# A fused cross-attention and mixture-of-experts block on one core: attention runs ahead, the feed-forward lags three steps, the second norm moves to ScalarE

## The edit

- The first statistics (mean and variance of x) are taken in three batches of 4, 6 and 6 tiles at the beginning, with two batched inverse roots, instead of tile by tile in every step. The load of x is in three parts accordingly; the second is issued on SyncE's queue ahead of the feed-forward weights.
- The masked keys of tile 0 are made on VectorE. The transposed probabilities of tiles 0 and 1 go to the gate and up banks, so that the next tile's scores don't wait for them.
- In a step, gate and up now belong to tile s-3 (before s-2), and the products to s-4. The step is a loop for s = 4 to 12; what comes before and after it is written out for each engine.
- The second norm (x2ln) is computed on ScalarE as rstd*x + shift, where GpSimd makes shift = -mean*rstd; before, VectorE did it.
- For tile 15, the last router arithmetic and half of the weighing move from GpSimd to VectorE, and up is computed ahead of gate.
- The store of tile 0 is issued behind the context load of tile 7, and later stores alternate with context loads.

The removed step functions are in the code above; the diff is cut to the new functions and orders.

```diff
+        batches = [slice(0, 4), slice(4, 10), slice(10, n_tiles)]
+        roots = [slice(0, 4), slice(4, n_tiles)]
...
+        AHEAD = 2
+
+        def pT_bank(t, c):
+            return (ps_g, ps_u)[c][:, :] if t < AHEAD else s_banks[c]
...
+            eng.dma_start(x_all[:, batches[i], :], x_tiles[:, batches[i], :]).then_inc(x_in[i], 16)
...
             sp.dma_start(ca[:], consts_a).then_inc(consts_in[0], 16)
             sp.dma_start(cb[:], consts_b).then_inc(consts_in[1], 16)
+            load_x(sp, 1)
...
+            for t in range(2, 8):
+                load_context(sp, t)
+            for t in range(8, n_tiles):
+                store(t - 8)
+                load_context(sp, t)
+            for t in range(n_tiles - 8, n_tiles):
+                store(t)
...
+            def second_norm(t):
+                act.wait_ge(x2T_ready, t)
+                act.wait_ge(shift2_ready, t + 1)
+                act.activation(x2ln[:], x_all[:, t, :], ACT.Identity, scale=rstd2[:, t:t + 1],
+                               bias=shift2[:, t:t + 1]).then_inc(x2ln_ready, 1)
...
+            copy_keys(0); copy_queries(0); gate_factors(); copy_values(0); copy_keys(1); copy_queries(1)
+            copy_values(1); exponentials(0, 0); exponentials(0, 1); copy_probs(0, 0); copy_keys(2); round_weights(0)
+            copy_queries(2); copy_probs(0, 1); round_weights(1); exponentials(1, 0); exponentials(1, 1)
+            copy_values(2); copy_probs(1, 0); copy_probs(1, 1); copy_keys(3); exponentials(2, 0); exponentials(2, 1)
+            copy_probs(2, 0); copy_queries(3); second_norm(0); copy_probs(2, 1); copy_second_norm(0); copy_values(3)
+            tanh(0, 0); exponentials(3, 0); exponentials(3, 1); copy_keys(4); copy_queries(4); copy_probs(3, 0)
+            tanh(0, 1); second_norm(1); copy_probs(3, 1); top_ratio(0); copy_values(4)
+            for s in range(4, 13):
+                copy_second_norm(s - 3)
+                copy_keys(s + 1)
+                exponentials(s, 0)
+                tanh(s - 3, 0)
+                exponentials(s, 1)
+                copy_queries(s + 1)
+                copy_products(s - 4, 0)
+                copy_products(s - 4, 1)
+                copy_probs(s, 0)
+                copy_probs(s, 1)
+                top_ratio(s - 3)
+                tanh(s - 3, 1)
+                second_norm(s - 2)
+                copy_values(s + 1)
...
+            copy_second_norm(14); tanh(14, 0); copy_products(12, 0); copy_products(12, 1); top_ratio(14)
+            tanh(14, 1); second_norm(15); copy_products(13, 0); copy_second_norm(15); copy_products(13, 1)
+            top_ratio(15); tanh(15, 0); copy_products(14, 0); tanh(15, 1); copy_products(14, 1)
+            copy_products(15, 0); copy_products(15, 1)
...
+            def first_inverse_roots(i):
+                tiles = roots[i]
+                count = tiles.stop - tiles.start
+                pool.wait_ge(mv1_ready, 1 + 2 * i)
+                pool.tensor_tensor(ve1[:, tiles], mv1[:, tiles, 1], pows[:, 2:3].broadcast_to([P, count]), ALU.add) \
+                    .then_inc(ve1_done, 1)
+                pool.wait_ge(ve1_done, i + 1)
+                pool.tensor_tensor(rstd1[:, tiles], ve1[:, tiles], pows[:, 0:1].broadcast_to([P, count]), ALU.pow) \
+                    .then_inc(rstd1_ready, 1)
...
             def second_inverse_root(t):
...
+                pool.wait_ge(mv2_ready, t + 1)
+                pool.tensor_tensor(ve2[:, t:t + 1], mv2[:, t, 1:2], pows[:, 2:3], ALU.add).then_inc(ve2_done, 1)
+                pool.wait_ge(ve2_done, t + 1)
+                pool.tensor_tensor(rstd2[:, t:t + 1], ve2[:, t:t + 1], pows[:, 0:1], ALU.pow).then_inc(rstd2_done, 1)
+                pool.wait_ge(rstd2_done, t + 1)
+                pool.tensor_scalar(shift2[:, t:t + 1], mv2[:, t, 0:1], rstd2[:, t:t + 1], pows[:, 1:2],
+                                   ALU.mult, ALU.mult).then_inc(shift2_ready, 1)
...
+            first_inverse_roots(0); masked_keys(pool, 1); masked_keys(pool, 2); split_weights(0); split_weights(1)
+            masked_keys(pool, 3); second_inverse_root(0); first_inverse_roots(1); second_inverse_root(1)
+            masked_keys(pool, 4); top_share(0)
+            for s in range(4, 13):
+                top_picks(s - 4)
+                router_weights(s - 4)
+                weigh(pool, s - 4, 0)
+                weigh(pool, s - 4, 1)
+                second_inverse_root(s - 2)
+                masked_keys(pool, s + 1)
+                top_share(s - 3)
+            second_inverse_root(11); top_picks(9); router_weights(9); weigh(pool, 9, 0); weigh(pool, 9, 1)
...
+            second_inverse_root(15); top_picks(14); router_weights(14); weigh(pool, 14, 0); weigh(pool, 14, 1)
+            weigh(pool, 15, 1)
...
+            def first_stats(i):
+                dve.wait_ge(x_in[i], 16)
+                for t in range(batches[i].start, batches[i].stop):
+                    stats = dve.bn_stats(st1[:, t, :], x_all[:, t, :])
+                stats.then_inc(st1_done, 1)
+                dve.wait_ge(st1_done, i + 1)
+                for t in range(batches[i].start, batches[i].stop):
+                    mean = dve.bn_aggr(mv1[:, t, :], st1[:, t, :])
+                mean.then_inc(mv1_ready, 1)
...
-            def second_norm(t, k):
-                dve.wait_ge(rstd2_ready, t + 1)
-                dve.tensor_scalar(x2ln[:], tile_of(x_all, t), mv2[:, 0:1], rstd2[:, 0:1], ALU.subtract, ALU.mult) \
-                   .then_inc(x2ln_ready, 1)
...
+            def last_denominator(t):
+                dve.wait_ge(hw_ready[1], t)
+                dve.wait_ge(e21_ready, t + 1)
+                dve.tensor_tensor(den2[:], e21[:], pows[:, 3:4], ALU.add).then_inc(den2_done, 1)
+
+            def last_share(t):
+                dve.wait_ge(den2_done, t + 1)
+                dve.reciprocal(top_p[:, 0:1], den2[:]).then_inc(p1_done, 1)
+                dve.tensor_copy(top_atf[:], top_at[:])
+
+            def last_second_share(t):
+                dve.wait_ge(p1_done, t + 1)
+                dve.tensor_tensor(top_p[:, 1:2], e21[:], top_p[:, 0:1], ALU.mult).then_inc(p2_done, 1)
+
+            def last_picks(t):
+                dve.wait_ge(p2_done, t + 1)
+                for i in range(2):
+                    pick_i = dve.tensor_scalar(pick[:, i, :], iota, top_atf[:, i:i + 1], top_p[:, i:i + 1],
+                                               ALU.is_equal, ALU.mult)
+                pick_i.then_inc(picked, 1)
+
+            def last_weights(t):
+                dve.wait_ge(picked, t + 1)
+                dve.tensor_tensor(rw[:, 0:EXPERTS], pick[:, 0, :], pick[:, 1, :], ALU.add).then_inc(rw_done, 1)
...
+            masked_keys(dve, 0)
+            first_stats(0)
+            maximum(0); shift(0, 0); shift(0, 1); first_stats(1); maximum(1); shift(1, 0); shift(1, 1)
+            inverse_denominators(0); attention_output(0); maximum(2); first_residual(0); shift(2, 0)
+            second_stats(0); shift(2, 1); second_mean(0); inverse_denominators(1); first_stats(2)
+            second_norm_rest(0); attention_output(1); maximum(3); first_residual(1); shift(3, 0); second_stats(1)
+            shift(3, 1); gated(0, 0); second_mean(1); inverse_denominators(2); router_logits(0); attention_output(2)
+            gated_up(0, 0); router_max(0); gated(0, 1); first_residual(2); router_index(0); second_stats(2)
+            gated_up(0, 1); second_mean(2)
+            for s in range(4, 13):
+                if s >= 5:
+                    second_residual(s - 5)
+                maximum(s)
+                second_norm_rest(s - 3)
+                shift(s, 0)
+                shift(s, 1)
+                inverse_denominators(s - 1)
+                attention_output(s - 1)
+                router_logits(s - 3)
+                gated(s - 3, 0)
+                router_max(s - 3)
+                gated_up(s - 3, 0)
+                first_residual(s - 1)
+                router_index(s - 3)
+                second_stats(s - 1)
+                gated(s - 3, 1)
+                second_mean(s - 1)
+                gated_up(s - 3, 1)
...
+            first_residual(15); second_stats(15); second_mean(15); gated_up(14, 0); gated(14, 1); router_index(14)
+            second_residual(12); gated_up(14, 1); second_norm_rest(15); router_logits(15); router_max(15)
+            router_index(15); gated(15, 0); last_denominator(15); gated_up(15, 0); last_share(15)
+            second_residual(13); gated(15, 1); last_second_share(15); gated_up(15, 1); last_picks(15)
+            last_weights(15); weigh(dve, 15, 0); second_residual(14); second_residual(15)
...
+            projections(0); pe.wait_ge(consts_in[1], 16); keep_warm(6, ps_o); scores(0); projections(1)
+            keep_warm(4, ps_o); projections(2); probs_transposed(0, 0); scores(1); probs_transposed(0, 1)
+            keep_warm(3, ps_o); weighted_values(0); scores(2); probs_transposed(1, 0); probs_transposed(1, 1)
```

(129 more changed lines are left out.)

339 lines of the change are left out of this document (115 added, 224 removed).

## The computation

```python
# attention: 16 heads of 8 features; keys and values come from ctx
q = layernorm(x) @ w_q.T ; k = ctx @ w_k.T ; v = ctx @ w_v.T
a = softmax(q k^T / sqrt(8)) v
x = x + tanh(g_xattn) * (a @ w_o.T)
# feed-forward: 8 experts of 64 features, the best 2 per token, and a shared expert of 128
y = layernorm(x)
top_v, top_i = top_k(y @ Wr + expert_bias, 2) ; rw = scatter(softmax(top_v))
h = silu(y @ Wg) * (y @ Wu)
out = x + tanh(g_ffn) * (sum_e rw_e * (h_e @ Wd_e) + (silu(y @ Sg) * (y @ Su)) @ Sd)
```

## Baseline

| | before |
|---|---|
| time, median of 3 runs (lowest, highest) | 148.95 us (148.46, 149.34) |
| profiled execution: time, span | 148.23 us, 146.5 us |
| granted TensorE clock, mean | 1.00 of full speed |
| busy: TensorE, VectorE, ScalarE, GpSimd | 135.1, 119.5, 86.2, 97.8 us |
| row_max of tiles 0, 4, 13, 15 starts at | 10.49, 37.75, 106.04, 121.15 us |
| busy from 61.60 to 68.80 us (7.20 us): TensorE, VectorE, ScalarE, GpSimd | 7.20, 6.88, 4.77, 5.49 us |
| busy from 139.00 to 146.50 us (7.50 us): the same | 3.42, 1.30, 0.84, 2.71 us |

### One profiled run, no edit

The page is one execution under the profiler, slowest core; times in us unless marked ns, Lnnn a source line. Parts: engine busy times, 40 slices in busy tenths (PEclk is TensorE's granted clock), DMA queues, the critical chain, the costliest instruction groups (busy, mean ns, idle before and its releaser), DMA issues.

```text
span 146.5 us, 4722 instructions
## 1 busy us (share of the span) xinstructions
PE 135.1 (92%) x1800; PEld 115.7 (79%) x1800; DVE 119.5 (82%) x338; ACT 86.2 (59%) x262; POOL 97.8 (67%) x235
## 2 busy tenths in 40 slices
PE   7939899999999999999999999999999999997953
PEld 7929697679797979798989797988888887885733
DVE  4036478999999999999999999999999989977520
ACT  2316584939393939494857575766757584633510
POOL 1062756297969696969696877878695956467670
DMA  5981011010101010010101020201000000000000
GB/s 137 278 359 45 4 36 39 2 40 4 56 4 44 10 40 18 22 36 21 37 24 37 3 57 0 60 0 58 0 18 7 18 0 22 0 22 0 18 18 18
DMA packets 5493, 5.91 MB, mean 40 GB/s; under 512 B 608, under 2 KB 4832, under 8 KB 5472
## 3 DMA queue, kind: packets, MB, share of 16 engines
q1 hardware_dynamic: 4896, 4.31, 9.7%
q10 hardware_dynamic: 576, 1.31, 2.8%
HBM read 4.57 MB, written 1.05 MB: 38 GB/s over the span
## 4 chain that ended last, share of the span: by engine, by line
ACT 39%; DVE 39%; issue 6%; POOL 5%; PE 5%; DMA 4%; ACTq 0%; DVEq 0%; POOLq 0%
ACT probs L301 14%; DVE row_max L467 13%; ACT pT L305 9%; DVE probs L474 7%; ACT hT L321 6%; ACT th L313 6%; DVE sg L535 5%; DMA x_all<-x 4%; DVE x2ln L508 3%; DVE x_all L549 2%; DVE x2l L513 2%; ACT e L317 2%; DVE hu L544 2%; DVE mv L463 2%; ACT qT L281 1%
## 5 line engine op out<-in xcount | busy, mean ns | idle before, releaser
L301 ACT ACTIVATE probs<-probs,rstd 128x512 f32<-128x512 f32 x32 | 22.8, 720 | 14.6 <-DVE probs L474 14.6
L467 DVE TENSOR_REDUCE row_max<-ps_s 128x16 f32<-128x1024 f32 x16 | 19.5, 1219 | 5.4 <-PE ps_s L620 5.4
L222 POOL TENSOR_TENSOR hw<-hu,rw 128x384 f32<-128x384 f32 (+1 forms) x32 | 22.5, 725 | 1.3
L702 PE MATMUL ps_o<-we,hT 128*128 128x128 f32 x160 | 20.5, 275 | 0.2 <-ACT hT L321 0.2
L474 DVE TENSOR_TENSOR probs<-ps_s,row_max 128x512 f32<-128x512 f32 x32 | 20.5, 682 | 0.1
L628 PE MATMUL ps_s<-cb,probs 128*128 128x128 f32 x128 | 19.9, 278 | 0.1
L390 POOL TENSOR_TENSOR rstd<-ve,pows 128x1 f32<-128x1 f32 x32 | 17.9, 559 | 2.5
L702 PEld LDWEIGHTS ps_o<-we,hT 128*128 128x128 f32 x160 | 19.2, 191 | 0.4 <-issue 0.4
L305 ACT COPY pT<-ps_s 128x512 f32<-128x512 f32 x32 | 19.2, 604 | 0.3 <-PE ps_s L628 0.2
L309 ACT CAST x2h<-ps_g 128x128 fp32r<-128x128 f32 x16 | 4.3, 267 | 25.0 <-PE ps_g L665 25.0
L396 POOL TENSOR_TENSOR km<-kT,ca 128x512 f32<-128x512 f32 x16 | 16.7, 1042 | 2.6 <-ACT kT L278 2.6
(11 more groups left out here) (70 smaller groups left out, 318.7 us busy)
## 6 DMA issues: line engine op xcount, KB each, us to landing
ctx<-ctx_x SPq DMA_DIRECT2D x14, 128.0 KB, 2.2
out<-x_all SPq DMA_DIRECT2D x16, 64.0 KB, 1.5
x_all<-x ACTq DMA_DIRECT2D x1, 768.0 KB, 10.0
we<-w_ffn SPq DMA_DIRECT2D x1, 576.0 KB, 9.9
we<-w_ffn SPq DMA_DIRECT2D x1, 388.0 KB, 6.9
ca<-consts_a SPq DMA_DIRECT2D x1, 258.0 KB, 3.2
ctx<-ctx_x ACTq DMA_DIRECT2D x2, 128.0 KB, 5.5
x_all<-x ACTq DMA_DIRECT2D x1, 256.0 KB, 5.9
```

The lines of the kernel that those rows point to most:

```text
L222: eng.tensor_tensor(hw[:, part[f]].rearrange("p (e f) -> p e f", f=FE), hu[:, part[f]].rearrange("p (e f) -> p e f", f=FE), rw[:, e0:e1].r ...
L301: act.activation(half, half, ACT.Exp, scale=rstd1[:, bass.ds(t, 1)]).then_inc(probs_ready[c], 1)
L467: dve.tensor_reduce(row_max[:].rearrange("p (q h) -> p q h", h=4), ps_s[:, :, 0:4 * SEQ].rearrange("p q (h k) -> p q h k", k=SEQ), AX.X, A ...
L702: mm = pe.matmul(Y2, hT[:, c, :], we[:, E_D + P * c:E_D + P * (c + 1)], start=(c == 0), stop=(c == CHUNKS - 1))
```

## Forecast, written ahead of the run

The prediction took a repeating 7.59 us step, and a beginning and ending where engines wait on one another, as setting the time. Gains of 4 us (beginning) and 1 us (steps), ending about even, sum to 5 us: 143.8 us, range 140.0 to 147.3.

## Timing with the edit

New time over old: 0.9751, so faster.

The changed kernel took 145.19 us (median of 4 runs, 145.03 to 145.64) beside 149.04 us before (4 runs, 148.46 to 149.34): a ratio of 0.9751, 95% interval [0.9713, 0.9788]. The profiled execution took 145.17 us with a span of 143.4 us, 3.1 us less than before.

What follows compares the result with a forecast made beforehand.

Steps and rivals of the forecast that it cites:

- The beginning: Up to tile 4's row_max: VectorE's summed operations end near 33.7 instead of 37.75, 4 us earlier.
- The steps: Nine repeating steps: work leaving VectorE lies beside TensorE's work, so only 0.1 us saved in each, 1 us.
- The ending: From tile 13's row_max: 28.5 us to the last second statistics, then 12.2, against 26.6 and 13.8: about the same.
- The way to the other side: New 0.3 us wait per step, beginning gains only 1 us, extra tile costs 3 us: 153.6 us; slower given 0.09.

Runs made afterwards that it cites:

- the early start alone: Kernel before with x in three loads, first statistics in three batches and tile 0's masked keys on VectorE, all else unchanged: 148.35 us, ratio 0.9945.
- the lag of three with every step alike: Changed kernel with its loop body used for every step, tiles 0 and 1's probabilities in the score banks, last router on GpSimd: 152.32 us, ratio 1.0207.

## Review

### Why the prediction was right, and which of its terms were mis-sized

The forecast was 143.8 us, 5 us less than before: 4 us from the beginning, 1 us from nine shorter steps, and an ending that gives and takes about the same. (These terms make 143.95 us; with the steps at their exact 0.9 us and the 0.3 us that the ending's own figures add, 144.35.) Measured were 145.19 us, 3.85 us less. The direction and the range held, and the beginning is where the gain is. But the beginning was forecast 3.25 us too small and the loss in the ending 4.0 us too small; that they cancelled, and left the forecast 1.4 us off, is luck.

**Main cause.** The beginning is shorter by more than the ending is longer: row_max of tile 4 starts at 30.41 us instead of 37.66, 7.25 us earlier, and the ending returns 4.30 us of it. The 7.25 us have three parts. The first 2.57 us are won up to the first row_max: tile 0's masked keys stood behind the inverse root on GpSimd and started at 8.52 us there; on VectorE they start at 6.12. About 0.65 us of this is chance: a run with the same early start, in which TensorE's first matmuls got faster at 5.44 us, as they did in the kernel before at 5.46, had its first row_max at 8.57 instead of 7.92. The next 2.0 to 2.5 us are the idle gate and up banks, which take the transposed probabilities of the first two tiles, so that the next scores don't wait for the copies: with these banks given up it took 24.49 us from tile 0 to tile 4 instead of 22.49 (22.01 in a run with the same beginning and a first row_max as late), and the loss falls between tiles 1 and 2 (6.07 us instead of 4.01). The remaining 2.2 to 2.7 us of that way are the rest of the change, above all the longer lag and the written orders, which the runs don't divide; the early start alone took 27.63 us there.

No part carries the net gain alone. With the banks alone given up the kernel took 149.81 us, 1.0106 [1.0036, 1.0176] of the kernel before, and nothing was left of the gain (in its profiled execution 1.3 of the 3.2 us lost lie in a later first row_max and not in the banks). The early start alone made the kernel before 148.35 us (0.9945; 146.99 in the one run at full clock), and the lag of three with every step alike made 152.32 us (1.0207).

**The steps: right in kind, 1 us forecast, 0.15 us measured.** The forecast said that the work taken from VectorE lies beside TensorE's up, down and scores and so saves almost nothing, 0.1 us a step. The usual step went from 7.59 to 7.55 us, and the nine together from 68.29 to 68.14, since the first and the last now took 7.61 and 7.71 us. With the second norm put back on VectorE from tile 2 on, the step was again 7.55 us and the kernel took 144.70 us; VectorE's wait for tanh in eight steps fell from 4.4 to 2.5 us instead. Taking work from an engine that is 95% busy (6.88 of 7.20 us) gave next to nothing: the changed kernel's steps are TensorE's queue, and the kernel before, whose chain ran through VectorE and ScalarE, kept a step of 7.58 us when 0.45 us of statistics were taken from VectorE alone. By occupation TensorE looked full in both kernels (7.20 of 7.20 us; 60.35 of 60.40 after); its weight loads filled 52.76 of 60.40 us. The Trainium skill, "Trainium Kernel Development and Optimization", Performance Expectations, calls matmul busy time a bad metric for how close a kernel is to its roofline, since matmuls are pipelined, and names the weight loads' busy share among the good ones. No run here tests that; what showed the limit of the step were the order of the queue and the waits at the step's end.

**The beginning: 4 us forecast, 7.25 us measured.** The sum of VectorE's operations put row_max of tile 4 near 33.7; it came at 30.41. Before the change only single statistics could be read (0.27 and 0.18 us), and these make 7.2 us for 16 tiles; in batches they took 4.71 us (six tiles 1.25 and 0.51 us), which is 2.5 of the 3.3 us. The sum also counted no waits and did not ask what removes them. In the changed kernel the 2.1 us that VectorE waits before tile 4 happen to be offset by its operations, most of which start about 0.1 us before the one ahead has ended. Without the banks row_max of tile 4 came at 33.74 us, the forecast's own figure, but with 3.9 us of VectorE's waits for scores in it, against 1.6 us with the banks.

**The ending: 0.3 us forecast, 4.3 us measured.** The step of the prediction that failed is "the ending gives and takes about the same". It had two halves.
First, fitting the extra feed-forward tile in was to take 1.9 us and took 3.3 us up to the last tile's second statistics. A lag of three run to the end in equal steps took 45.77 us from row_max of tile 13, against 40.55 with a lag of two: one step of feed-forward alone, 5.2 us. The written ending brought this to 44.85 us, 0.9 us better and no more. The forecast counted 25.8 us of VectorE's operations and a tenth for waits. The operations were right: VectorE was busy for 24.80 of the 30.04 us. The waits were wrong: 5.2 us instead of 2.7 (before, 2.2 of 26.71 us). The longest were for the high part of the second norm from ScalarE (1.4 us) and for GpSimd's router weights (1.2 us).
Second, the last stretch was to shrink from 13.8 to 12.2 us and grew to 14.81. These rows of the changed kernel's timeline show where:

```profile
130.54 0.49 ACT L318 ACTIVATE x2ln<-x_all,shift,rstd 128x128 f32<-128x128 f32 x1 [1.28 <-POOL shift L409]
...
133.19 0.17 DVE L513 TENSOR_TENSOR logits<-ps_u,cb 128x8 f32<-128x8 f32 x1 [1.02 <-PE ps_u L707]
...
134.84 0.15 DVE L540 TENSOR_TENSOR den<-e,pows 128x1 f32<-128x1 f32 x1
...
136.68 0.42 DVE L533 TENSOR_TENSOR hu<-sg,ps_u 128x256 f32<-128x256 f32 x1
...
137.73 0.56 DVE L219 TENSOR_TENSOR hw<-hu,rw 128x384 f32<-128x384 f32 x1
```

The second norm now waits for GpSimd's shift as well: from the second statistics to the low part x2l it takes 3.28 us (128.59 to 131.87) instead of 2.57; with the norm put back on VectorE from tile 2 on it took 2.71. And the router of the last tile did not get faster on VectorE: from the logits to the first weighing it takes 4.54 us (133.19 to 137.73) instead of 3.68 on GpSimd in the kernel before (137.00 to 140.68) and 3.89 on GpSimd in the changed kernel with equal steps to the end. Each operation is short on VectorE, but between them its queue holds the gated products, a wait of 0.54 us for tanh and one residual, while GpSimd had nothing else to do.

**The way to the other side** that the prediction named (a new wait of 0.3 us in each step, only 1 us gained in the beginning, 3 us lost by the extra tile) came true in its last part: the extra tile cost 3.3 us. A new wait did come into each step, 0.55 us of VectorE for tanh, but the step did not get longer by it.

**What stays open.** How the written beginning would do with a lag of two was not tried; so how much of what was won between tiles 0 and 4, beyond the 2.0 to 2.5 us of the banks, is owed to the lag and how much to the written orders is not settled. With the early start alone VectorE worked 24.20 us on that way, in the changed kernel 20.21, since a tile's feed-forward has moved out of it; with every step alike this brought nothing (27.94 us, part of it at about half the clock). That the earlier first row_max carries the whole net gain was refuted, but the first row_max differed by up to 1.3 us between runs with the same beginning, so its part in the 7.25 us is known only to about that.

### What to carry to other kernels

Ask of a software pipeline's first steps which buffers are still idle: banks that later stages will own can carry the early stages' results, and a wait between tiles goes away. A longer lag is a loan, paid back at the other end with one step of whatever has been put off, here 5.2 us; it paid here only with a beginning that was rewritten to use it. Before moving work off the busiest engine, look at whose queue ends the step; and a chain of short operations went faster here on an engine with an empty queue than on the one with the shorter operations.

### What the runs showed of the hardware

TensorE's granted clock fell to half where the engine had been little busy. The end of the run in which the kernel before got only the batched statistics and tile 0's keys on VectorE, by windows (us; us of PE, PEld, DVE, ACT, POOL busy; granted clock; DMA):

```profile
137.00:139.00 2.00, 1.82 (x14) 1.60 (x14) 1.52 (x7) 1.15 (x4) 1.15 (x5) 1.00 0.00 0
139.00:141.00 2.00, 0.56 (x6) 0.37 (x4) 0.56 (x2) 0.00 (x0) 1.77 (x5) 1.00 0.08 24
141.00:143.00 2.00, 1.76 (x11) 1.32 (x12) 0.00 (x0) 0.84 (x2) 0.54 (x1) 0.94 0.03 8
143.00:146.00 3.00, 1.23 (x6) 0.93 (x5) 0.35 (x1) 0.00 (x0) 0.00 (x0) 0.50 0.08 22
```

After 0.56 us of work in 2 us the clock went from 1.00 (2.4 GHz) to 0.50 (1.2 GHz) for the last matmuls. Nine of the ten runs of this kernel had a mean clock of 0.983 to 0.987 and took 148.2 to 148.4 us; the tenth, at 0.998, took 146.99. The kernel before did likewise: its runs beside the experiments took 148.1 to 148.5 us at 0.998 to 1.00 and 149.1 to 149.9 at 0.976 to 0.988, whereas all four of the change were at 1.00. So the 3.85 us between the medians most likely hold about 0.8 us of the clock; the other 3.1 us are the difference of the two profiled spans, both at 1.00.

The opening differs between runs as well. In the seven profiles with tile 0's keys on VectorE the first row_max came between 7.87 and 9.25 us, in the same order as TensorE's first matmuls got faster. The first projection of tile 0 in the changed kernel (row_max at 7.92) and in its run with the probabilities of tiles 0 and 1 put back into the score banks (9.25):

```profile
4.80 0.39 PE L632 MATMUL ps_qkv<-ca,ctx 128*128 128x128 f32 x2
5.47 0.63 PE L632 MATMUL ps_qkv<-ca,ctx 128*128 128x128 f32 x2
```

The pairs took 0.39 us from 4.35 us on in the one and still 0.63 us at 6.32 in the other. The profile's granted clock reads 1.00 in both openings, so it does not show this.

The Trainium skill, "TensorE: Matmul & The Clock Gate", Part 1, says that a gate halves this clock after idle time, and that the number of slow matmuls at the start of a kernel varies from run to run. These runs agree with the first by the 0.50 of the last window above, and with the second as far as the openings of two kernels with the same first steps can show it.
